# Spreading VectorE's pieces over the gathers of a graph network with attention

### Which function is being tuned?

```python
# message layer, per edge (MUL = 8)
t = silu(silu(radial @ W1 + b1) @ W2 + b2) @ W3 + b3        # 4 x 8 x 8 weights of the edge
W00, W110, W01, W10 = split(t)
hs_e, hv_e = hs[src], hv[src]                                # gathered rows
m0 = ALPHA * (einsum('eu,euw->ew', hs_e * sh0, W00) + INV_SQRT3 * einsum('eui,ei,euw->ew', hv_e, sh1, W110))
m1 = ALPHA * (einsum('eu,ei,euw->ewi', hs_e, sh1, W01) + einsum('eui,euw->ewi', hv_e * sh0, W10))
x = layernorm(x + h_self + segment_sum(concat(m0, m1), dst) / 4)
# attention layer, over the same edges
e = leaky_relu((x @ a1)[src] + (x @ a2)[dst])
alpha = segment_softmax(e, dst)
out = layernorm(x + segment_sum(x[src] * alpha, dst))
```

### What does the change do?

In the attention half each run of three gathers gets a semaphore of its own, and seven of VectorE's eleven pieces first wait until a given run of the next block's gathers has landed. In the message half the closing operations of an iteration (four operations, then the carry and four scans) become sixteen smaller steps, which stand one by one between the products and reductions of the next iteration; the reduced products get a second buffer. ScalarE collects two iterations later, in its third slot. The choice of a destination row is made an iteration ahead, and its gather stands after the fourth slot. SyncE refills one iteration further ahead of the store.

```diff
-SEARCHES = 103
-assert NP_ * NJ == N and NJ + 2 <= SEARCHES < ITERS and SEARCHES % 2 == 1
+SEARCHES = 102
...
+CHUNK = 3
+CHUNKS = BT // CHUNK
+BEFORE_PIECE = {0: 0, 2: 1, 4: 2, 5: 3, 7: 4, 8: 5, 9: 6}
...
-        red = sb("red", [P, NC, MUL, CT])
+        red = [sb(f"red{i}", [P, NC, MUL, CT]) for i in range(2)]
...
-        ring_in = [sem(f"ring_in{i}") for i in range(2)]
+        ring_in = [[sem(f"ring_in{i}_{c}") for c in range(CHUNKS)] for i in range(2)]
...
             refill(0)
+            refill(1)
             with sp.Fori(0, ITERS // 2 - 1) as pair:
                 for m in range(2):
-                    refill(pair * 2 + m + 1)
+                    refill(pair * 2 + m + 2)
                     store_sums(pair * 2 + m, m)
-            refill(ITERS - 1)
...
             def next_block(b, pair, k):
-                sp.wait_ge(ring_in[k], pair * (16 * BT) + 16 * BT)
+                sp.wait_ge(block_step, b * BLOCK_STEPS + 1)
                 sp.dma_start(idx1[:, k, :], src[:, bass.ds(b * BT + 2 * BT, BT)]).then_inc(idx1_in[k], 16)
...
                 for t in range(BT):
-                    gather(ring[:, k, t, :], table[:, :], idx1[:, k, t:t + 1]).then_inc(ring_in[k], 16)
+                    gather(ring[:, k, t, :], table[:, :], idx1[:, k, t:t + 1])\
+                        .then_inc(ring_in[k][min(t // CHUNK, CHUNKS - 1)], 16)
...
                 gather_tiles(k)
-                if k == 2:
-                    gather_dst_row(0)
+            gather_dst_row(0)
             with pool.Fori(1, SEARCHES) as it:
                 for k in range(SLOTS):
                     gather_again(it, k)
-                    if k == 2:
-                        gather_dst_row(it)
+                gather_dst_row(it)
...
             def search(it, k):
                 if k == 0:
-                    choose_row(it)
+                    count_firsts(it)
                 if k == 2:
                     count_row(it)
                 if k == 3:
-                    count_firsts(it)
+                    choose_row(it + 1)
...
-                    if k == 1:
-                        spread_keep(it, m, CT)
                     if searching:
                         search(it, k)
-                    if k == SLOTS - 1 and before is not None:
-                        collect(it - 1, 1 - m, before, CT)
+                    if k == 2:
+                        if before is not None:
+                            collect(it - 2, m, before, CT)
+                        spread_keep(it, m, CT)
...
+            choose_row(0)
             iteration(0, 0, None, True)
-            with act.Fori(0, SEARCHES // 2) as pair:
-                iteration(pair * 2 + 1, 1, pair, True)
+            iteration(1, 1, None, True)
+            with act.Fori(0, SEARCHES // 2 - 1) as pair:
                 iteration(pair * 2 + 2, 0, pair, True)
-            with act.Fori(SEARCHES // 2, ITERS // 2 - 1) as pair:
-                iteration(pair * 2 + 1, 1, pair, False)
+                iteration(pair * 2 + 3, 1, pair, True)
+            with act.Fori(SEARCHES // 2 - 1, ITERS // 2 - 2) as pair:
                 iteration(pair * 2 + 2, 0, pair, False)
-            iteration(ITERS - 1, 1, ITERS // 2 - 1, False, 1)
+                iteration(pair * 2 + 3, 1, pair, False)
+            iteration(ITERS - 2, 0, ITERS // 2 - 2, False)
+            iteration(ITERS - 1, 1, ITERS // 2 - 2, False, 1)
+            collect(ITERS - 2, 0, ITERS // 2 - 1, CT)
...
+            def by_sh(it, tiles):
+                return sh_v[:, bass.ds(it, 1), :, 0:tiles].rearrange("p o k t -> p (o k) t")
+
+            def by_sh1(it, m, tiles, i):
+
+                if i == 0:
+                    dve.wait_ge(red_ready, it + 1)
+                dve.tensor_tensor(tmp[:, i, :, 0:tiles], red[m][:, 1, :, 0:tiles],
+                                  by_sh(it, tiles)[:, 1 + i:2 + i, :].to_broadcast([P, MUL, tiles]), ALU.mult)
+
+            def by_sh0(it, m, tiles, j):
+
+                ins = dve.tensor_tensor(red[m][:, j, :, 0:tiles], red[m][:, j, :, 0:tiles],
+                                        by_sh(it, tiles)[:, 0:1, :].to_broadcast([P, MUL, tiles]), ALU.mult)
+                if j == NC - 1:
+                    ins.then_inc(scaled, 1)
+
+            def message(it, m, tiles, j):
+
+                out = msgs(m, tiles).rearrange("p (j w) t -> p j w t", j=4)
+                if j == 0:
+                    dve.wait_ge(scaled, it + 1)
+                    dve.tensor_tensor(out[:, 0, :, :], red[m][:, 0, :, 0:tiles], red[m][:, 2, :, 0:tiles], ALU.add)
+                else:
+                    ins = dve.tensor_tensor(out[:, j, :, :], tmp[:, j - 1, :, 0:tiles], red[m][:, 2 + j, :, 0:tiles],
+                                            ALU.add)
+                    if j == 3:
+                        ins.then_inc(msgs_ready, 1)
...
+            def finish(it, m, tiles, step):
+
+                if step < 3:
+                    by_sh1(it, m, tiles, step)
+                elif step < 7:
+                    by_sh0(it, m, tiles, step - 1)
+                elif step < 11:
+                    message(it, m, tiles, step - 7)
+                elif step == 11:
+                    carry_in(it, m, tiles)
+                else:
+                    scan(it, m, step - 12, tiles)
+
             def groups(it, m, behind, ahead=HALF):
 
                 for k in range(SLOTS):
                     g = it * SLOTS + k
                     h = k // HALF
-                    products(g, k, k % 2, it * 2 + h)
+                    product_a(g, k, k % 2, it * 2 + h)
+                    if behind is not None:
+                        finish(behind, 1 - m, CT, 4 * k)
+                    product_b(k, k % 2)
                     if k % HALF == HALF - 1:
                         bsum(it * 2 + h + 1, it + 1 if h else it, 1 - h, ahead if h else HALF)
-                    if k == 0 and behind is not None:
-                        carry_in(behind, 1 - m, CT)
-                    red_k = reduce(g, k)
+                    if behind is not None:
+                        finish(behind, 1 - m, CT, 4 * k + 1)
+                    reduce_a(g, k, m)
+                    if behind is not None:
+                        finish(behind, 1 - m, CT, 4 * k + 2)
                     if k % HALF == HALF - 1:
                         bsum_end(it * 2 + h + 1, 1 - h, ahead if h else HALF)
-                    if behind is not None:
-                        scan(behind, 1 - m, k, CT)
+                    red_k = reduce_b(k, m)
                     if k == SLOTS - 1:
                         red_k.then_inc(red_ready, 1)
-                        messages(it, m, CT)
+                    if behind is not None:
+                        finish(behind, 1 - m, CT, 4 * k + 3)
...
-            products(LAST, 0, 0, 2 * ITERS)
-            carry_in(ITERS - 1, 1, CT)
-            for part in range(D // PIECE):
-                scan(ITERS - 1, 1, part, CT)
-            reduce(LAST, 0).then_inc(red_ready, 1)
+            product_a(LAST, 0, 0, 2 * ITERS)
+            product_b(0, 0)
+            for step in range(16):
+                finish(ITERS - 1, 1, CT, step)
+            reduce_a(LAST, 0, 0)
+            reduce_b(0, 0).then_inc(red_ready, 1)
             dve.wait_ge(sums_ready, ITERS - 1)
-            messages(ITERS, 0, REST)
-            carry_in(ITERS, 0, REST)
-            for part in range(D // PIECE):
-                scan(ITERS, 0, part, REST)
+            for step in range(16):
+                finish(ITERS, 0, REST, step)
...
+            def landed(pair, k, chunk):
+                tiles = CHUNK if chunk < CHUNKS - 1 else BT - CHUNK * (CHUNKS - 1)
+                dve.wait_ge(ring_in[k][chunk], pair * (16 * tiles) + 16 * tiles)
+
+            def softmax_block(b, pair, k, following=True):
                 n = b * BLOCK_STEPS
                 edges = bass.ds(b * BT, BT)
                 top = run[:, k, :, SW - 1]
-                dve.wait_ge(ring_in[k], pair * (16 * BT) + 16 * BT)
+                landed(pair, k, CHUNKS - 1)
                 dve.tensor_tensor(score[:, 0, :], ring[:, k, :, D], filled[:, edges], ALU.add)\
                    .then_inc(block_step, 1)
                 dve.wait_ge(block_step, n + 1)
@@ -887,13 +935,20 @@
                 dve.wait_ge(block_step, n + 4)
                 dve.tensor_tensor(diff[:, 0, :], diff[:, 0, :], top[:, 1:], ALU.subtract)\
                    .then_inc(block_step, 1)
+                def beside(piece):
+
+                    if following and piece in BEFORE_PIECE:
+                        landed(pair + k, 1 - k, BEFORE_PIECE[piece])
+
                 dve.wait_ge(exp_ready, b + 1)
                 for f in range(0, D, MUL):
+                    beside(f // MUL)
                     ins = dve.tensor_tensor(acc[k][:, f:f + MUL, :].rearrange("p f t -> p t f"),
                                             acc[k][:, D, :].unsqueeze(2).to_broadcast([P, BT, MUL]),
```

(28 more changed lines are left out.)

### Where does the old version spend its time?

One profiled execution on the slowest core, in us unless ns is written; L12 is line 12 of the kernel. 1 busy time (PEld: TensorE's weight loads), 2 busy tenths in 40 slices (PEclk: granted clock), 3 DMA queues, 4 the chain that ended last, 5 costly groups with the idle time before them and its releaser, 6 DMA issues.

```text
span 9839.2 us, 45807 instructions
## 1 busy us (share of the span) xinstructions
PE 3160.1 (32%) x8550; PEld 1981.1 (20%) x8550; DVE 4186.5 (43%) x6221; ACT 1930.3 (20%) x3181; POOL 6749.1 (69%) x6664
## 2 busy tenths in 40 slices
PE   5666666666666666565630000000000000000000
PEld 3434333343433343333320000000000000000000
DVE  6666676766676766677632111111111111111112
ACT  2333333333333333222200100000000000000000
POOL 5666666666666666666657777777777777777776
PEclk7777777777777777777755555555555555555555
DMA  2111111111111111111111111111111111111111
GB/s 77 35 36 35 34 36 34 37 35 36 35 36 35 35 36 35 31 28 30 30 22 23 27 25 25 25 25 25 25 25 25 25 25 25 25 25 25 25 25 23
DMA packets 320586, 300.13 MB, mean 31 GB/s; under 512 B 173460, under 2 KB 276999, under 8 KB 319903
## 3 DMA queue, kind: packets, MB, share of 16 engines
q0 software_dynamic: 216352, 159.92, 12.7%
q1 hardware_dynamic: 104220, 140.09, 4.2%
HBM read 188.98 MB, written 110.53 MB: 30 GB/s over the span
## 4 chain that ended last, share of the span: by engine, by line
POOL 48%; issue 27%; DVE 11%; another core or an unknown queue 8%; DMA 3%; ACT 2%; PE 2%; DVEq 0%; POOLq 0%; ACTq 0%; SPq 0%
POOL prod L317 33%; POOL rows L317 13%; DMA rows<-in_x_wide,idx 2%; DVE prod L664 2%; DVE red L678 2%; DVE red L676 2%; POOL starts L321 1%; POOL dst_row L317 1%; DVE red L690 1%; DVE msgs L712 1%; DVE tmp L687 1%; DVE prod L659 1%; PE tpw L417 1%; ACT hid L469 1%
## 5 line engine op out<-in xcount | busy, mean ns | idle before, releaser
L317 POOL DMA_INDIRECT prod<-table,idx x3125 | 3280.0, 1050 | 1077.2 <-issue 1077.2
L317 POOL DMA_INDIRECT rows<-in_x_wide,idx x3126 | 3070.9, 982 | 1120.3 <-issue 944.1
L417 PE MATMUL tpw<-w3s,hid 128*128 128x256 f32 x6252 | 2052.4, 495 | 280.3 <-DVE prod L664 259.5
L417 PEld LDWEIGHTS tpw<-w3s,hid 128*128 128x128 f32 x6252 | 1526.0, 252 | 938.5 <-DVE prod L664 329.1
L869 DVE TENSOR_TENSOR score<-prod,big 128x25 f32<-128x25 f32 x125 | 25.3, 203 | 3669.6 <-DMA prod<-table,idx 3669.6
L438 PE MATMUL hid<-ident,ends 128*33 128x128 f32 x2 | 0.6, 420 | 4351.1 <-DVEq L920 4351.1
L410 PE MATMUL hid<-hid,w2s 128*128 128x384 f32 x1044 | 575.9, 640 | 1523.2 <-ACT hid L463 1245.7
L469 ACT ACTIVATE hid<-hid,b2s 64x384 f32<-64x384 f32 x1044 | 600.3, 575 | 1873.1 <-remote 1078.0
L659 DVE TENSOR_TENSOR prod<-tpw,rows 128x1152 f32<-128x1152 f32 x521 | 697.0, 1338 | 535.1 <-remote 518.0
L438 PEld LDWEIGHTS hid<-ident,ends 128*33 128x33 f32 x2 | 0.2, 144 | 4351.2 <-DVEq L920 4351.2
L676 DVE TENSOR_REDUCE red<-prod 128x144 f32<-128x1152 f32 x521 | 702.9, 1349 | 4.5
(11 more groups left out here) (142 smaller groups left out, 2613.6 us busy)
## 6 DMA issues: line engine op xcount, KB each, us to landing
scan<-prod SPq DMA_DIRECT2D x125, 425.0 KB
rows<-in_x_wide,idx POOLq DMA_INDIRECT x3126
prod<-table,idx POOLq DMA_INDIRECT x3125
scan<-sums SPq DMA_DIRECT2D x130, 384.0 KB
rad<-in_radial_t SPq DMA_DIRECT2D x262, 48.0 KB
big<-in_sh SPq DMA_DIRECT2D x1, 6288.0 KB
idx<-in_src SPq DMA_DIRECT2D x262, 6.0 KB
msgs<-scan,end_i POOLq DMA_INDIRECT x200
```

The costliest lines, as they stand in the source:

```text
L317: return pool.indirect_dma_start(out=dest, out_offset=None, in_=source, in_offset=bass.IndirectOffsetOnAxis(ap=index, axis=0))
L417: mm = pe.matmul(tpw_v(b)[:, t, :], hid2[:, b, at:at + P], w3s[:, :], start=True, stop=True)
```

### What were the times without the change?

| what | before |
|---|---|
| time, median of 3 runs | 9840.68 us (9834.74 to 9849.67) |
| profiled execution: time, span | 9840.99 us, 9839.2 us |
| busy: GpSimd (POOL), VectorE (DVE), TensorE (PE), ScalarE (ACT) | 6749.1, 4186.5, 3160.1, 1930.3 us |
| the 16 DMA engines' share by the gathers' queue | 12.7% |
| chain that ended last: POOL, issue, DVE | 48%, 27%, 11% |
| same chain, "another core or an unknown queue" | 8% |

### What was predicted before the run?

The prediction took GpSimd's 6,250 gathers, issued one behind the other, to bound both halves. 9840 us less 200 (attention half) and 40 (message half) gave 9600 us, 9150 to 9840 in 8 cases of 10.

### Did it help?

The edit cost 1.2% of the run time.

The changed kernel takes 9958.38 us (median of 6 runs, 9954.92 to 9963.52), the kernel before 9840.58 us (median of 6, 9834.74 to 9849.67). The ratio is 1.012, with a 95% interval of 1.0106 to 1.0133: slower by 1.2%. The profiled execution after has a span of 9959.1 us, before 9839.2 us.

The account below looks back on a forecast made before the run.

Parts of the forecast that it names:

- the three steps: Attention half: 200 us back from collisions; message half: 40 us for the longer list of small operations; VectorE's stall stays.
- VectorE has slack, so the longer list of small operations costs little: Message half: more, smaller VectorE operations cost little as VectorE has slack; 40 us counted in the sum as gained.
- The burst of scans costs the attention half 2.46 us a block, and two thirds of 305 us come back: Attention half: gathers meeting VectorE's burst lose 2.46 us a block, 305 us over 124 blocks; two thirds, 200 us, return.
- VectorE's unexplained stall moves from one gather to another and stays: Message half: GpSimd's wait behind VectorE's 10.14 us stall of unknown cause stays; were it gone, about 6 us in 130 iterations.
- The way in which the time could end on the other side: VectorE's stall comes twice an iteration, costing 3 us more in 130 iterations; attention returns only 150 us: 10080 us; slower 0.17.
- the 150 us given back by attention: Attention half: the smaller gain assumed in the slower case of 10080 us, in place of 200 us.

### Why was the prediction wrong?

9600 us was forecast, a gain of 240 us; the change cost 118 us. Two of the three steps failed: 200 us expected from the attention half did not come, and the message half lost about 116 us where 40 were to be gained.

**"VectorE has slack, so the longer list of small operations costs little": this is where the measured loss comes from.** The main cause is that GpSimd's one long stop in each iteration of the message half grew, from 6.4 to 8.0 us with a search for the ends of the nodes and from 6.3 to 8.1 us without. Over the half that is 210.3 us more idle time ahead of its gathers; the gathers themselves became 94.3 us shorter, as the change meant, and the difference, 116.0 us, is nearly all of the 119.9 us between the two profiled spans. VectorE's slack was real, but it lay in one place: at the end of an iteration, where VectorE stood for 3 to 10 us waiting for TensorE. The burst of message steps stood ahead of that wait and cost the path only the stretched gathers, 94.3 us in all. The change took the steps out of it and put them between the products, where TensorE's buffers, the gathers' buffers and the stop's end all wait for VectorE. Where VectorE doesn't idle between two products, their starts, 5.6 to 6.3 us apart before in nearly all cases, are 6.1 to 6.9 us apart after. The stop has two parts, from the last gather to the first completion of TensorE that is recorded behind it, and from there to the next gather. With the steps spread they were 3.95 and 3.78 us in iterations with a search (medians), with the steps alone put back in a burst, on the same chip, 2.64 and 3.51 us. So spreading them cost 1.3 us in the first part, and in the second 0.27 us, the one small step between the two products that end the stop. Why the completions come later isn't shown. That TensorE's last matmuls are late is not enough: the completion came no earlier in stops where they had ended ahead of the last gather.

The second half of the same cause is the search's new order. It made the gather of a destination row the last one ahead of the stop, and the next gather now needs VectorE's second product (3.78 us) instead of ScalarE's choice of a row (2.80 us): with that order alone put back the two parts were 3.65 and 2.80 us. That both are needed was shown by runs: with the search order alone put back the kernel took 9799.01 us, with the steps alone put back in a burst 9815.07 us, on a chip where the kernel before takes 9810.43 us. Against the changed message half on that chip they give back 122.9 and 115.7 us of the gathers' time, each about the whole loss. So the two gains are not parts of a sum, which would be twice the loss: both shorten the same stop. The burst, put back, also stretches gathers again by 117.3 us, which takes half of its idle gain of 233.0 us. With both put back four runs lay between 9800.19 and 10224.42 us, so what the two give together was not settled.

**"The burst of scans costs the attention half 2.46 us a block, and two thirds of 305 us come back": nothing came back.** The gathers did slow down where the burst ran, and stopped slowing there. The loss went elsewhere in the block. The timeline after:

```profile
7007.33 0.47 DVE L962 TENSOR_TENSOR_SCAN msgs<-msgs,tpw 128x150 f32<-128x150 f32 x1 [3.30 <-DMA prod<-table,idx]
7007.38 0.94 POOL L320 DMA_INDIRECT prod<-table,idx  x1 [0.30 <-issue]
...
7010.10 1.24 POOL L320 DMA_INDIRECT prod<-table,idx  x1 [0.53 <-issue]
7011.02 0.31 DVE L962 TENSOR_TENSOR_SCAN msgs<-msgs,tpw 128x75 f32<-128x75 f32 x1 [3.23 <-DMA prod<-table,idx]
...
7011.64 1.79 POOL L320 DMA_INDIRECT prod<-table,idx  x1 [0.30 <-issue]
7013.74 1.10 POOL L320 DMA_INDIRECT prod<-table,idx  x1 [0.30 <-issue]
7015.70 0.95 POOL L320 DMA_INDIRECT prod<-table,idx  x1 [0.86 <-issue]
```

The scan at 7007.33 runs beside a gather of 0.94 us: no collision. Yet gathers of 1.24, 1.79 and 1.10 us follow with little work on VectorE (a scan of 0.31 us). 25 undisturbed gathers, 0.945 us with 0.30 us of idle time each, would take 31.1 us. A block took 34.86 us before and 34.87 us after; with 8 of VectorE's 11 pieces of a block left out it took 34.84 us, with the loads of the next indices left out 34.86 us. So each loses 3.7 to 3.8 us, whatever the place, and the collisions were the place of a loss that something else fixes, at 1.394 us for one gather. The prediction took a slow stretch beside a burst for its effect, without asking whether the sum over a block would change. What fixes the pace wasn't found; the store of each block and ScalarE's work were in all of these runs.

**"VectorE's unexplained stall moves from one gather to another and stays": right, and too mild.** It stayed and grew. It is TensorE's completions, held up late in an unbroken run of gathers and mostly seen only 2 to 4 us after a pause begins. A pause of about 2.4 us put into the kernel before let them come 1.5 us after the last gather instead of 3.35 and cut the stop behind it from 6.15 to 4.25 us, but cost more than it gave (9850.42 us against 9810.43). The way in which the time could end on the other side, a stall that comes twice an iteration and costs 3 us more, had the right place, the message half: ScalarE's waits without a named releaser, in the stretch from 1000 to 4000 us, rose to

```profile
ACT hid L471 <- remote: 1486.5, 132, 18.5
```

(us in total, times, longest), from 553.9 us in 114 waits. But with the steps put back in a burst these waits are as long (1475.7 us) and the kernel is as fast as before. Only the stop they run into counts: 1.7 us more an iteration, of which 0.7 us came back as shorter gathers, and not 3. And the 150 us given back by attention, which that sum also held, were zero.

On the collision itself the message half bears out the Trainium skill, "SBUF — State Buffer", section "Who interferes with whom": a VectorE instruction with two inputs in SBUF contends with a GpSimd instruction that reads SBUF. The trace agrees there, with 1.70 and 2.29 us for a gather beside the burst of message steps and 0.94 us without. The attention half's pace doesn't follow from it, as 34.84 us a block without 8 of 11 pieces shows.

### What carries over to other kernels?

Slack of an engine has a place: work that stands where the engine waits anyway is cheap, and the same work spread between the instructions that others wait for need not be; look at what waits for each new place. A gather that is slow beside a burst shows where time is lost, not that the burst costs it: take the sum over a whole block, and leave the burst out once, before counting it as a gain. Two changes can lengthen the same wait so that undoing either gives back about the whole, so undo them one by one and both.

### What was not expected of the hardware?

- TensorE's completions reached the waiting engines late, 18 us after the recorded (modelled) end of the matmuls in one iteration, while GpSimd issued a gather every 1.25 us, and then mostly came together, within 0.25 us, 2.84 to 4.33 us after the last gather's end in 90% of the bursts of before. In the first 3 us of a run of gathers 122 of 123 were on time; 18 to 30 us into one, none of 299. All recorded updates by VectorE and ScalarE came within 0.3 us of the end of their instructions, 99% of them within 0.02 us. Whether the matmuls themselves or only their completions are held isn't told apart by these records, nor what holds them. The Trainium skill, "Runtime: NRT & Kernel Launch", section "Instruction fetch mechanics", says that a taken branch can make an engine wait for code loaded by DMA; the trace shows no instruction packets between about 190 and 4950 us, so it isn't that here.
- In the attention half an unbroken run of gathers keeps 34.84 to 34.87 us for 25, with VectorE's pieces in a burst, spread, or mostly gone, where a gather that runs alone takes 0.945 us after 0.30 us, 31.1 us for 25.
